# LayerNorm apply and gate rounding moved from VectorE to ScalarE, with shorter quantiser steps and a new order of parts

**Profile.** One profiled execution on the slowest core, in us unless ns is written; L12 is line 12 of the kernel. 1 busy time (PEld: TensorE's weight loads), 2 busy tenths in 40 slices (PEclk: granted clock), 3 DMA queues, 4 the chain that ended last, 5 costly groups with the idle time before them and its releaser, 6 DMA issues.

```text
span 863.7 us, 13094 instructions
## 1 busy us (share of the span) xinstructions
PE 648.3 (75%) x3560; PEld 490.6 (57%) x3588; DVE 737.2 (85%) x1735; ACT 494.8 (57%) x1046; POOL 433.6 (50%) x501
## 2 busy tenths in 40 slices
PE   0622466898889798979798979898989889773542
PEld 0110325786768576767676767676777767451321
DVE  3779795258799999999999999999999998999663
ACT  1153732375766666667676757585767675663421
POOL 2222521135464656565655656564646473756433
PEclk9955778999999999999999999999999999795765
DMA  8478301120101011110101110111101010110100
GB/s 326 177 324 292 131 0 50 35 61 14 49 20 55 27 50 43 31 45 30 43 30 43 30 43 30 43 36 37 43 30 32 19 48 3 49 31 0 31 13 13
DMA packets 17821, 51.96 MB, mean 60 GB/s; under 512 B 2880, under 2 KB 3712, under 8 KB 16880
## 3 DMA queue, kind: packets, MB, share of 16 engines
q1 hardware_dynamic: 17488, 50.92, 17.4%
q10 hardware_dynamic: 288, 0.52, 0.2%
HBM read 47.10 MB, written 4.33 MB: 60 GB/s over the span
## 4 chain that ended last, share of the span: by engine, by line
DVE 44%; PE 27%; issue 17%; POOL 5%; ACT 3%; DMA 2%; DVEq 1%; SPq 1%; POOLq 0%; ACTq 0%
DVE arena L841 9%; PE bank L1317 8%; PE bank L1372 6%; PE bank L1310 4%; DVE ln_st L772 3%; PE bank L1363 3%; PE bank L1445 2%; DVE arena L784 2%; DVE arena L1010 2%; DVE qa_am L812 2%; POOL ln_rstd L425 1%; DVE qu_dx L828 1%; DVE qo_dx L828 1%; DVE arena L979 1%; DVE arena L1109 1%
## 5 line engine op out<-in xcount | busy, mean ns | idle before, releaser
L1363 PE MATMUL bank<-arena,w 128*128 128x256 f32 x512 | 126.7, 394 | 0.0
L1372 PE MATMUL bank<-arena,w 128*128 128x256 f32 x512 | 120.5, 391 | 0.5 <-ACT arena L603 0.5
L1363 PEld LDWEIGHTS bank<-arena,w 128*128 128x128 f32 x512 | 98.4, 197 | 14.8 <-issue 0.5
L1372 PEld LDWEIGHTS bank<-arena,w 128*128 128x128 f32 x512 | 98.3, 197 | 14.1 <-ACT arena L603 0.7
L423 POOL TENSOR_TENSOR ln_ve<-ln_mv,eps_ln 128x2 f32<-128x2 f32 x64 | 13.8, 216 | 164.0 <-DVE ln_mv L777 164.0
L1297 PE MATMUL bank<-ident,arena 128*128 128x128 f32 x448 | 68.2, 283 | 30.1 <-DVE arena L784 14.2
L1445 PE MATMUL bank<-tern_wm,qTm 128*128 128x512 bf16 x228 | 69.7, 403 | 27.7 <-DVE arena L1010 17.6
L483 POOL TENSOR_TENSOR arena<-arena,row_nm 128x1024 f32<-128x1024 f32 x32 | 76.2, 2382 | 6.9 <-ACT junk_u L664 6.9
L1297 PEld LDWEIGHTS bank<-ident,arena 128*128 128x128 f32 x448 | 51.1, 145 | 40.6 <-issue 33.1
L841 DVE TENSOR_SCALAR arena<-arena,qa_qs 128x256 f32<-128x256 f32 x96 | 71.0, 806 | 0.0
L1317 PE MATMUL bank<-arena 128*128 128x256 f32 x256 | 61.5, 383 | 3.1 <-DVE arena L859 3.1
(11 more groups left out here) (209 smaller groups left out, 1713.9 us busy)
## 6 DMA issues: line engine op xcount, KB each, us to landing
arena<-rows_d SPq DMA_DIRECT2D x32, 384.0 KB, 3.8
arena<-wa_dram SPq DMA_DIRECT2D x12, 768.0 KB, 10.1
arena<-x_dram SPq DMA_DIRECT2D x16, 256.0 KB, 2.6
arena<-rows_d SPq DMA_DIRECT2D x16, 256.0 KB, 3.4
out_dram<-arena SPq DMA_DIRECT2D x16, 256.0 KB, 2.1
arena<-Wc_dram SPq DMA_DIRECT2D x1, 3072.0 KB, 14.3
arena<-wm_dram SPq DMA_DIRECT2D x1, 2048.0 KB, 7.8
w<-W_dram SPq DMA_DIRECT2D x2, 1024.0 KB, 8.8
```

Of the source, the lines that this page charges most:

```text
L1363: last = te.matmul(bank[3 - q % 2][:, m * S:(m + 1) * S], w1[:, k, (2 * q + m) * P:(2 * q + m + 1) * P], h2T[:, k, :], start=k == 0, stop= ...
L1372: last = te.matmul(bank[3][:, c * S:(c + 1) * S], w2[:, k, c * P:(c + 1) * P], g[:, k, :], start=k == 0, stop=k == HC - 1)
```

**Starting point.**

| | before |
|---|---|
| median of 3 runs | 865.04 us |
| span of the profiled execution | 863.7 us |
| PE (TensorE matmul) busy | 648.3 us, 75% |
| PEld (weight load) busy | 490.6 us, 57% |
| DVE (VectorE) busy | 737.2 us, 85% |
| ACT (ScalarE) busy | 494.8 us, 57% |
| POOL (GpSimd) busy | 433.6 us, 50% |

**Computes.**

```python
# block 0: attention and MLP, modulated by the condition
h = _layernorm(x, ln1_g, ln1_b) * (1.0 + g1) + be1
Q, K, V = h @ Wq + bq, h @ Wk + bk, h @ Wv + bv
attn = jax.nn.softmax(Q @ K.T / sqrt(dim)) @ V
x = x + a1 * attn
h = _layernorm(x, ln2_g, ln2_b) * (1.0 + g2) + be2
h = jax.nn.gelu(h @ W1 + b1); h = jax.nn.gelu(h @ W2 + b2)
x = x + a2 * h
# block 1: gated recurrence and gated MLP on quantised activations
def _act_quant(x):
    scale = 127.0 / jnp.clip(jnp.max(jnp.abs(x), axis=-1, keepdims=True), 1e-05)
    return jnp.clip(jnp.round(x * scale), -128, 127) / scale
def _bitlinear(x, w, nw, b=None):
    xn = x * jax.lax.rsqrt(jnp.mean(jnp.square(x), axis=-1, keepdims=True) + 1e-08) * nw
    return _act_quant(xn) @ _weight_quant(w).T          # + b
mx = _layernorm(x) * (1 + sc_msa[:, None, :]) + s_msa[:, None, :]
i = _bitlinear(mx, wi, ni)
f = jax.nn.sigmoid(_bitlinear(mx, wf, nf))
i = jax.nn.silu(i) * (1 - f)
o = _hgrn_scan(i, f)                                    # h[t] = f[t] h[t-1] + i[t]
g = _bitlinear(mx, wg, ng)
o = _rmsnorm(o, gn, 1e-05) * jax.nn.silu(g)
x = x + g_msa[:, None, :] * _bitlinear(o, wo, no_)
mlp_in = _layernorm(x) * (1 + sc_mlp[:, None, :]) + s_mlp[:, None, :]
x = x + g_mlp[:, None, :] * _hgrn_mlp(mlp_in, wm1, nm1, wm2, nm2)
```

**Modification.** The first two LayerNorms are applied on ScalarE as `scale * x + bias`, with the bias -mean * rstd made by GpSimd. The three gate inputs (i, f, g) are rounded on ScalarE in the same way. The forget gate's `0.5 * th + 0.5` moves behind its transpose, into the evacuation that ScalarE does anyway, and the tile `f` goes. A quantiser's scales take three small VectorE steps instead of five, with constants folded into the weight means and the sum of squares, and one or two more small steps on GpSimd. `SCHEDULE` has the same parts in a new order, each with the same lag.

```diff
@@ -4,24 +4,24 @@
 SCHEDULE = [
-    ("sq_so", 5), ("q_mm", 2), ("so_rstd", 5), ("silu0", 6), ("mx_a", 4), ("ln3_rstd", 4), ("qT", 2), ("vv", 5),
-    ("u0", 6), ("k_mm", 2), ("gates1", 6), ("sq_o", 5), ("silu1", 6), ("xn2T", 3), ("val1", 6), ("kT", 2),
-    ("mx_b", 4), ("z_o", 5), ("h2T", 3), ("load_rows2", 5), ("am_o", 5), ("gates2", 6), ("u1", 6), ("o_rstd", 5),
-    ("z_i", 4), ("s_mm", 2), ("score_max", 2), ("silu2", 6), ("z_f", 4), ("quant_o", 5), ("val2", 6), ("am_i", 4),
-    ("gates3", 6), ("sq_u0", 6), ("sq_a", 4), ("u2", 6), ("v_mm", 2), ("z_g", 4), ("up0", 3), ("silu3", 6),
-    ("qTo_mm", 5), ("val3", 6), ("am_f", 4), ("ln1_norm", 1), ("exp", 2), ("up1", 3), ("a_rstd", 4), ("int_o", 5),
-    ("am_g", 4), ("u3", 6), ("g0", 3), ("scales_ifg", 4), ("yo", 5), ("xb", 2), ("up2", 3), ("sq_u1", 6), ("g1", 3),
-    ("gate_o", 5), ("round_i", 4), ("qT_i", 4), ("round_f", 4), ("z_u0", 6), ("round_g", 4), ("x4", 5), ("up3", 3),
-    ("qT_f", 4), ("z_u1", 6), ("int_i", 4), ("v", 2), ("ln4_moments", 5), ("ln4_rstd", 5), ("int_f", 4), ("my_a", 5),
-    ("g2", 3), ("g3", 3), ("u_rstd", 6), ("am_u", 6), ("probT_mm", 2), ("qT_g", 4), ("yi", 4), ("down0", 3),
-    ("my_b", 5), ("load_x", 0), ("load_rows0", 0), ("int_g", 4), ("si", 4), ("quant_u", 6), ("yf", 4), ("sq_m", 5),
-    ("row_sums", 2), ("z_m", 5), ("am_m", 5), ("m_rstd", 5), ("th", 4), ("yg", 4), ("down1", 3), ("forget", 4),
-    ("probT", 2), ("qT_u0", 6), ("sg", 4), ("int_u0", 6), ("qT_u1", 6), ("gelu2", 3), ("av_mm", 2),
-    ("ln1_moments", 0), ("qT_u2", 6), ("fT_mm", 4), ("int_u1", 6), ("sgg", 4), ("qT_u3", 6), ("int_u2", 6),
-    ("quant_m", 5), ("ipT_mm", 4), ("x2", 2), ("int_u3", 6), ("gate2", 3), ("ln1_rstd", 0), ("xn1T", 1), ("fT", 4),
-    ("ln2_moments", 2), ("qTm_mm", 5), ("y_mm", 6), ("scan", 4), ("back", 3), ("ob", 4), ("load_rows1", 3),
-    ("gate_u", 6), ("x3", 3), ("ln2_rstd", 2), ("int_m", 5), ("ln2_norm", 2), ("val0", 5), ("hT", 1),
-    ("ln3_moments", 3), ("x5", 6), ("store", 6), ("gates0", 5)]
+    ("mx_a", 4), ("so_rstd", 5), ("sq_so", 5), ("q_mm", 2), ("vv", 5), ("k_mm", 2), ("u0", 6), ("silu0", 6),
+    ("qT", 2), ("sq_o", 5), ("ln3_rstd", 4), ("z_o", 5), ("silu1", 6), ("gates1", 6), ("kT", 2), ("mx_b", 4),
+    ("o_rstd", 5), ("z_i", 4), ("am_o", 5), ("u1", 6), ("xn2T", 3), ("quant_o", 5), ("val1", 6), ("a_rstd", 4),
+    ("h2T", 3), ("gates2", 6), ("u2", 6), ("z_f", 4), ("am_i", 4), ("int_o", 5), ("u3", 6), ("am_f", 4), ("am_g", 4),
+    ("s_mm", 2), ("val2", 6), ("gates3", 6), ("z_g", 4), ("silu2", 6), ("scales_ifg", 4), ("xb", 2), ("up0", 3),
+    ("score_max", 2), ("sq_a", 4), ("z_u0", 6), ("sq_u0", 6), ("x4", 5), ("qTo_mm", 5), ("z_u1", 6), ("gate_o", 5),
+    ("silu3", 6), ("ln1_moments", 0), ("val3", 6), ("ln1_norm", 1), ("g0", 3), ("up1", 3), ("ln4_moments", 5),
+    ("yo", 5), ("up2", 3), ("my_a", 5), ("up3", 3), ("qT_i", 4), ("ln4_rstd", 5), ("sq_u1", 6), ("ln1_rstd", 0),
+    ("v_mm", 2), ("load_x", 0), ("v", 2), ("u_rstd", 6), ("qT_f", 4), ("z_m", 5), ("down0", 3), ("qT_g", 4),
+    ("g1", 3), ("int_f", 4), ("m_rstd", 5), ("round_i", 4), ("probT_mm", 2), ("my_b", 5), ("am_u", 6),
+    ("round_f", 4), ("g2", 3), ("g3", 3), ("yi", 4), ("round_g", 4), ("load_rows2", 5), ("int_i", 4), ("exp", 2),
+    ("row_sums", 2), ("int_g", 4), ("down1", 3), ("quant_u", 6), ("probT", 2), ("qT_u0", 6), ("qT_u1", 6), ("yf", 4),
+    ("yg", 4), ("si", 4), ("qT_u2", 6), ("am_m", 5), ("load_rows0", 0), ("sgg", 4), ("int_u1", 6), ("qT_u3", 6),
+    ("quant_m", 5), ("sq_m", 5), ("ln2_rstd", 2), ("int_u0", 6), ("forget", 4), ("int_u3", 6), ("av_mm", 2),
+    ("fT_mm", 4), ("th", 4), ("sg", 4), ("int_u2", 6), ("x5", 6), ("load_rows1", 3), ("ipT_mm", 4), ("x2", 2),
+    ("ln2_moments", 2), ("qTm_mm", 5), ("gate2", 3), ("scan", 4), ("gate_u", 6), ("xn1T", 1), ("gelu2", 3),
+    ("y_mm", 6), ("val0", 5), ("x3", 3), ("store", 6), ("fT", 4), ("int_m", 5), ("ln3_moments", 3), ("back", 3),
+    ("hT", 1), ("ob", 4), ("ln2_norm", 2), ("gates0", 5)]
 ...
@@ -115,8 +115,12 @@
         magic_col = sb("magic_col", [P, 1])
-
-        EPS = {"ln12": EPS1, "ln34": 1e-6, "D": D * 1e-8, "H": H * 1e-8, "o": 4 * D * EPS1}
+        round_col = sb("round_col", [P, 1])
+
+        FLOOR = 1e-5 / 127.0
+        SQ = {"D": FLOOR * D ** -0.5, "H": FLOOR * H ** -0.5}
+        EPS = {"ln12": EPS1, "ln34": 1e-6, "D": SQ["D"] ** 2 * D * 1e-8, "H": SQ["H"] ** 2 * H * 1e-8, "o": 4 * D * EPS1,
+               "zero": 0.0}
         eps_col = {k: sb("eps_" + k, [P, T]) for k in EPS}
 ...
@@ -426,13 +434,34 @@
                 _, mv, ve, r = LN[k]
-                rstd(b, mv[:, :, 1], s[f"ln{k}_moments"], 2, 2, eps_col["ln12" if k < 3 else "ln34"], ve, r, s[f"rstd{k}"],
-                     *NORMED[k])
+                rstd(b, mv[:, :, 1], s[f"ln{k}_moments"], 2, 2, eps_col["ln34"], ve, r, s[f"rstd{k}"], *NORMED[k])
+
+            def ln_affine(b, k):
+
+                _, mv, ve, r = LN[k]
+                neg, shift = SHIFT[k]
+                wait(pool, s[f"ln{k}_moments"], b, 2, 2)
+                wait(pool, s[NORMED[k][0]], b.back(1))
+                gp.tensor_tensor(ve[:, :], mv[:, :, 1], eps_col["ln12"][:, :], ALU.add).then_inc(s[f"rstd{k}"], 1)
+                gp.tensor_tensor(neg[:, :], eps_col["zero"][:, :], mv[:, :, 0], ALU.subtract)
+                wait(pool, s[f"rstd{k}"], b, 1, 3)
+                gp.tensor_tensor(r[:, :], ve[:, :], neg_half[:, 0:T], ALU.pow).then_inc(s[f"rstd{k}"], 1)
+                wait(pool, s[f"rstd{k}"], b, 2, 3)
+                gp.tensor_tensor(shift[:, :], neg[:, :], r[:, :], ALU.mult).then_inc(s[f"rstd{k}"], 1)
-                q = QN[k]
-                rstd(b, q["ss"][:, :], s[f"q{k}_ss"], n, n, eps, q["ve"], q["r"], s[f"q{k}_r"], f"q{k}_steps", 5)
+                q, ready = QN[k], s[f"q{k}_r"]
+                wait(pool, s[f"q{k}_ss"], b, n, n)
+                wait(pool, s[f"q{k}_steps"], b.back(1), 3, 3)
+                gp.tensor_tensor(q["ve"][:, :], q["ss"][:, :], eps[:, :], ALU.add).then_inc(ready, 1)
+                wait(pool, ready, b, 1, 3)
+                gp.tensor_tensor(q["r"][:, :], q["ve"][:, :], neg_half[:, 0:T], ALU.pow).then_inc(ready, 1)
+                wait(pool, ready, b, 2, 3)
+                if k == "a":
+                    gp.tensor_tensor(q["rw"][:, :, :], q["r"][:, :].unsqueeze(1).broadcast_to([P, 3, T]),
+                                     wmean_ifg[:, :].unsqueeze(2).broadcast_to([P, 3, T]), ALU.mult)
+                gp.tensor_tensor(q["fl"][:, :], q["ve"][:, :], q["r"][:, :], ALU.mult).then_inc(ready, 1)
 ...
@@ -612,12 +642,12 @@
-            def sum_squares(k_, src, after, ak, an, ss, ready, used):
+            def sum_squares(k_, src, after, ak, an, ss, ready, used, un=3, scale=SQ["D"]):
                 def part(b):
                     wait(act, s[after], b, ak, an)
-                    wait(act, s[used], b.back(1), 1, 2)
+                    wait(act, s[used], b.back(1), 1, un)
                     for k in range(T):
-                        last = sc.activation(junk[k_][:, k, :], src(k), ACT.Square, accum_out=ss[:, k:k + 1])
+                        last = sc.activation(junk[k_][:, k, :], src(k), ACT.Square, scale=scale, accum_out=ss[:, k:k + 1])
                     last.then_inc(s[ready], 1)
 ...
@@ -629,21 +659,42 @@
-            def activated(mm, out, j, bk_, func, ready, free):
+            def activated(mm, out, j, bk_, func, ready, *free):
                     wait(act, s[mm], b)
-                    wait(act, s[free], b.back(1))
+                    for name in free:
+                        wait(act, s[name], b.back(1))
                     for k in range(T):
             def evac_f(b):
+
                 wait(act, s["fT_mm"], b)
                 wait(act, s["oT_ready"], b.back(1))
-                sc.activation(flat(fT), bank[4][:, :], ACT.Copy).then_inc(s["fT_ready"], 1)
+                sc.activation(flat(fT), bank[4][:, :], ACT.Copy, bias=0.5, scale=0.5).then_inc(s["fT_ready"], 1)
+
+            def normed(k, src, out, turned_, ready):
+                def part(b):
+                    wait(act, s[f"rstd{k}"], b, 3, 3)
+                    wait(act, s[turned_], b.back(1))
+                    for j in range(T):
+                        last = sc.activation(out[:, j, :], src(b)[:, j, :], ACT.Identity, bias=SHIFT[k][1][:, j:j + 1],
+                                             scale=LN[k][3][:, j:j + 1])
+                    last.then_inc(s[ready], 1)
+                return part
+
+            def round_ifg(j):
+                def part(b):
+                    wait(act, s["qa_steps"], b, 3, 3)
+                    for h in range(T):
+                        last = sc.activation(z3[j][:, h, :], z3[j][:, h, :], ACT.Identity, bias=round_col[:, 0:1],
+                                             scale=QN["a"]["qs"][:, j, h:h + 1])
+                    last.then_inc(s["z3q_ready"], 1)
+                return part
 ...
@@ -682,10 +736,10 @@
```

(104 more changed lines are left out.)

**Predicted.** VectorE bounded the kernel before and TensorE, at 35.8 us a batch, would come next. Of the 70 us to be had without gaps, half was taken, 35 us, from 865 to 830 us, range 806 to 852.

**After the run.** The edit saved 8.8% of the run time.

The changed kernel takes 789.89 us (median of 4 runs, 788.29 to 790.44) against 865.39 us of the kernel before in the same session: ratio 0.9121, 95% interval 0.9107 to 0.9134, 75.5 us less. The forecast was 830 us, with a range from 806 to 852.

A forecast was written before the change was run, and what follows sets the result against it.

The forecast's parts named there:

- VectorE sets the pace before: Middle of the kernel before: VectorE is busiest, 386 of 400 us, 39.1 us of work in a batch of about 40.5.
- VectorE would fall to 28.6 us a batch: VectorE after the change: about 28.6 us of work a batch, down from 39.1.
- the large steps: Normalising of the first two LayerNorms, gate rounding and forget gate's affine step, taken off VectorE: 8.0 us a batch.
- 2.5 for the quantisers: VectorE's quantisers: ar, qs and the slow dx in u and o give way to one step, 2.5 us a batch.
- ScalarE would come to about 32 us: ScalarE gains ten activations of 128x256, about 4.5 us a batch on 27.6, its five table loads included.
- TensorE is next, at 35.8 us a batch: After the change TensorE sets the pace, with 35.8 us of work a batch.
- 70 us as the most to be had: If TensorE ran without a gap, 4.7 us times 15 batches would go.
- I take half: TensorE's transposes still wait for ScalarE's roundings and a longer LayerNorm chain: gain 2.3 us a batch, 35 us in all.
- The way to the slower side: ScalarE delivers norms and roundings late, TensorE waits 1 us a batch more: 880 us; chance of slower 0.07.

**Why the time was missed.**

**The main cause of the outcome.** The 75 us come from the moved work and the new order together, and the order carries 38 of them once the work has moved. The four kernels that differ only in where the gates are rounded and in the order, all with the rest of the moved work, in us (in the new order VectorE rounds directly behind the gates' scales):

| | old order | new order | order brings |
|---|---|---|---|
| gates rounded on VectorE | 845.1 | 819.9 | 25 |
| gates rounded on ScalarE | 828.0 | 789.9 | 38 |
| rounding on ScalarE brings | 17 | 30 | |

From 865 to 845.1 us, 20 us, go to the rest of the moved work (norms, forget gate, quantisers) in the old order. The new order with the roundings alone moved reaches 805.2 us, 60 of the 75. Among the rest the norms count least: put back on VectorE alone they cost 3 us.

**VectorE sets the pace before: borne out.** It was 97% busy in the middle, and the moved work alone, in the old order, brought 37 us. With 8 of the 32 matmuls of the first MLP's up-projection left out, 1.84 us a batch less for TensorE, the kernel before got no faster (874.1 us; TensorE's clock fell in that run, which hides a small gain if there was one). The period was understated: 40.5 us averaged over all 15 intervals, against 41.7 us in steady state.

**VectorE would fall to 28.6 us a batch, by 8.0 for the large steps and 2.5 for the quantisers: too low.** It measured 273.1 us of 300 at 35.9 us a batch, 32.7 us; before it was 289.3 of 300 at 41.7, 40.2 us. So 7.5 us went where 10.5 were forecast. The large steps were priced too low: the stretch that was divided by 12.3 batches held the LayerNorm step of only ten. Over the nine steady batches the three steps took 80.3 us, 8.9 a batch. The quantisers were priced too high: their small steps fell only from 5.3 to 4.6 us a batch, 0.7. In u and o the long dx did go (1268 to 253 ns, 1028 to 420), but the gates' dx went from 172 to 2224 ns, by a hold behind GpSimd (last section). And the first modulation step went from 481 to 700 ns, four times a batch, 0.9 us given back that the sum did not have. (These three come to 8.7; the busy time fell by less, as it counts only once where two records overlap.)

**ScalarE would come to about 32 us: right.** It measured 274.4 us of 300 at 35.9 us a batch, 32.8 us. An added activation took 592 ns, above the 399 to 558 assumed.

**"TensorE is next, at 35.8 us a batch", with 70 us as the most to be had: the engine was close to the limit, but the room was put too small, and TensorE alone does not set the pace.** Over the nine steady batches TensorE was busy 36.6 us of 41.7 before and 35.1 of 35.9 after. From 41.7 to 35.1 are 6.6 us a batch where the forecast had 4.7, so 75 us could come where 70 were the most. TensorE's 1.5 us less go in part with its mean granted clock in these stretches, 0.98 before and 1.00 after; the rest stays open.

What repeats after the change is a loop through both engines: 29.7 us of TensorE's queue, then 6.7 us of VectorE's, with the gates' dx of 2.3 us in it, until the scaling of the recurrence's output projection frees a PSUM bank for TensorE. Leaving out the 1.84 us a batch of up-projection gave nothing (792.7 us), and TensorE's wait for that bank grew from 7.6 to 22.4 us of 400, because these matmuls lay in VectorE's part of the loop. That kernel says nothing on the other 29.7 us. ScalarE at 91% is the less likely pace: with the norms back on VectorE it was 85% busy and the kernel took 793.0 us. No run took the hold of the gates' dx away. By these rows it would bring at most the 0.8 us a batch in which TensorE is not busy, an estimate of 12 us in all, as the 6.0 us of matmuls that TensorE does meanwhile would then fill the time.

**"I take half", because transposes would wait for roundings in ScalarE's queue and for the longer LayerNorm chain: this is the step that failed.** It left TensorE idle 2.3 us a batch. With the moved work in the old order that is what came: TensorE was idle 2.4 us a batch, 0.8 of them in front of the transposes for roundings on ScalarE and 0.8 for the activation made from the LayerNorm, and the kernel took 828.0 us, against 830 forecast. The half itself was a guess, so that the number is so near is in part luck. In the new order all of TensorE's waits for ScalarE are gone, and so is VectorE's wait of 2.1 us a batch for the forget gate's transpose; TensorE is idle 0.8 us a batch, and the pace fell from 38.0 to 35.9 us. I had read the order as part of the same change and given it no term of its own; it was worth 38 us. TensorE's wait at the transposes of integers, which I expected to stay, fell from 2.5 us a batch (30.0 of 500) to 0.7 (7.6 of 400), and what ends it now is VectorE.

**The way to the slower side, ScalarE delivering the roundings late, did not come about.** Late roundings are dear, but they were late on VectorE: with the three gate roundings ahead of the fourth LayerNorm's moments the kernel took 859.8 us, directly behind their scales 819.9 us.

**What to carry to other kernels.**

When work moves between engines of a software pipeline and the order of parts changes with it, price the two apart: time the moved work in the old order, and give the order its own term. A part at the head of a chain over several engines (scales, rounding, transpose) is priced by when it is done, not by its busy time: six roundings of 2.1 us a batch cost 30 us in all, and the same six some places later 40 us more. And a busy share near 100% does not say what a kernel waits for: follow one loop of the pipeline from engine to engine. A test that takes work off an engine speaks only for the stretch of its queue that the work came from; here it came from 6.7 us in which TensorE filled the time.

**What the runs showed of the hardware.**

A VectorE step on six columns can last as long as a GpSimd product. The timeline of the kernel after:

```profile
393.77 2.36 POOL L512 TENSOR_TENSOR arena<-arena,row_nm 128x1024 f32<-128x1024 f32 x1
393.84 2.31 DVE L872 SCALAR_TENSOR_TENSOR qa_dx<-qa_am,qa_fl 128x6 f32<-128x6 f32 x1
```

Both end within 0.02 us of each other. The same instruction takes 509 ns on average with the old order of parts, and its form on two columns takes 161 ns in the quantiser m. The step reads two tensors from SBUF. The Trainium skill, SBUF — State Buffer, section "Who interferes with whom", says that a VectorE instruction with two SBUF inputs contends with a GpSimd instruction that reads SBUF, and that the later one blocks fully; the trace agrees. The order of parts does not remove such holds, it moves them to other steps. With the old order a step on two columns that reads one tensor (`nbias`, 170 ns after the change) took 1220 ns, and the quantiser u's dq took 1260 ns where it is 221 after the change:

```profile
409.79 1.26 POOL L481 TENSOR_TENSOR arena<-arena,row_ng 128x512 f32<-128x512 f32 x1
409.83 1.25 DVE L914 TENSOR_SCALAR nbias<-smax 128x2 f32<-128x2 f32 x1
```

I had expected the new dx to be short everywhere, and had called the old one a step with two operands, though it read one tensor and two constants: the form that was held in u and o (1268 ns) went, and another that can be held came. The roundings on VectorE differ in the same way: 863 ns each in the old order, 349 ns when they stand directly behind the scales, just after that hold has ended.

An activation that reads both scale and bias from columns takes 592 ns for 128x256, against 399 ns for a square with constants in the kernel before. The Trainium skill, ScalarE: Activation LUTs, section "What ACT_TABLE_LOAD costs", gives 186 ns plus 0.833 ns per element and about 93 ns for each such operand. Worked out for 256 elements that is an estimate of 585 ns with two such operands and 399 ns with none, and the rows agree.

Less work can slow TensorE's clock. With 1.84 us a batch taken off TensorE in the kernel before, the granted clock of the windows from 300 to 600 us fell to 0.93, 0.93 and 0.90, from 0.98, 0.97 and 1.00, and the kernel took some 8 us longer. Its two levels are 1.2 and 2.4 GHz, so by estimate a mean of 0.93 has 14% of the time at the lower one. The kernel with the late roundings shows it too (0.95, 0.97, 0.91), where TensorE waited up to 4.5 us at a stretch; the same kernel with early roundings stood at 1.00, 0.98 and 1.00. Part of the 40 us between them may be this clock; how much wasn't measured apart.
